# Two orders changed in a graph network kernel: VectorE's work on the keys, and TensorE's transposes of z

**Profile.** The page is one execution under the profiler, slowest core; times in us unless marked ns, Lnnn a source line. Parts: engine busy times, 40 slices in busy tenths (PEclk is TensorE's granted clock), DMA queues, the critical chain, the costliest instruction groups (busy, mean ns, idle before and its releaser), DMA issues.

```text
span 686.7 us, 11895 instructions
## 1 busy us (share of the span) xinstructions
PE 661.0 (96%) x4382; PEld 597.3 (87%) x4382; DVE 582.0 (85%) x1561; ACT 350.5 (51%) x683; POOL 205.9 (30%) x183
## 2 busy tenths in 40 slices
PE   8989999999999999999999999999999999999992
PEld 7778998989899898988989898898989889898871
DVE  5978889888898888889898888989888988888586
ACT  5554546455554744555474454547455464645321
POOL 0234133242513324241332424133242323323201
PEclk9999999999999999999999999999999999999997
DMA  8743331232333124232321423232142313100001
GB/s 292 140 114 49 106 78 47 86 99 64 77 107 79 47 62 113 74 77 85 79 68 62 109 78 77 65 101 68 63 100 86 76 48 103 37 1 32 1 1 61
DMA packets 75770, 53.43 MB, mean 78 GB/s; under 512 B 45248, under 2 KB 62528, under 8 KB 75712
## 3 DMA queue, kind: packets, MB, share of 16 engines
q1 hardware_dynamic: 75712, 52.66, 28.5%
HBM read 36.34 MB, written 8.39 MB: 65 GB/s over the span
## 4 chain that ended last, share of the span: by engine, by line
PE 86%; DVE 4%; ACT 2%; POOL 1%; issue 1%; POOLq 0%; ACTq 0%
PE bank L315 17%; PE bank L421 12%; PE bank L432 12%; PE bank L359 11%; PE bank L343 9%; PE bank L334 8%; PE bank L404 6%; PE bank L393 6%; PE bank L376 4%; PE bank L369 2%; POOL gy L1252 1%; DVE stats L843 1%; DVE x1T_lo L887 0%; DVE wide L892 0%; ACT HT L593 0%
## 5 line engine op out<-in xcount | busy, mean ns | idle before, releaser
L432 PE MATMUL bank<-W2T_hi,wide 128*128 128x256 f32 x512 | 93.4, 281 | 0.0
L616 ACT ACTIVATE r<-z 128x512 f32<-128x512 f32 x64 | 40.4, 631 | 100.0 <-DVE z L839 99.7
L1233 POOL TENSOR_TENSOR varp<-moments,eps_col 128x4 f32<-128x4 f32 x48 | 10.1, 210 | 270.2 <-DVE moments L852 270.2
L359 PE MATMUL bank<-W1T_hi,gy 128*128 128x512 f32 x256 | 83.3, 396 | 1.5 <-ACT gy L626 1.5
L432 PEld LDWEIGHTS bank<-W2T_hi,wide 128*128 128x128 f32 x512 | 79.8, 190 | 0.9 <-issue 0.2
L827 DVE SCALAR_TENSOR_TENSOR wide<-bank,Be,wide 128x256 fp32r<-128x256 f32 x128 | 54.0, 475 | 26.2 <-ACT wide L608 26.2
L608 ACT ACTIVATE wide<-bank,Be 128x256 fp32r<-128x256 f32 x128 | 53.8, 471 | 43.0 <-PE bank L315 41.2
L1252 POOL TENSOR_TENSOR gy<-y,gy 128x512 fp32r<-128x512 f32 x32 | 42.0, 1315 | 106.9 <-ACT gy L652 106.9
L432 PE MATMUL bank<-W2T_lo,wide 128*128 128x256 f32 x256 | 71.9, 281 | 0.0
L315 PE MATMUL bank<-gy,H 128*128 128x256 f32 x512 | 64.0, 284 | 3.0 <-POOL gy L1252 3.0
L315 PEld LDWEIGHTS bank<-gy,H 128*128 128x128 f32 x512 | 62.4, 192 | 3.4 <-issue 3.4
(11 more groups left out here) (139 smaller groups left out, 1610.4 us busy)
## 6 DMA issues: line engine op xcount, KB each, us to landing
adj_raw<-in_adj_dram SPq DMA_DIRECT2D x15, 1024.0 KB, 5.6
x_raw<-in_x_dram SPq DMA_DIRECT2D x16, 512.0 KB, 3.9
out_dram<-result SPq DMA_DIRECT2D x15, 512.0 KB, 3.2
row<-in_adj_dram SPq DMA_DIRECT2D x16, 256.0 KB, 4.2
maskrow<-in_nodemask_dram SPq DMA_DIRECT2D x16, 256.0 KB, 3.3
adj_raw<-in_adj_dram SPq DMA_DIRECT2D x4, 256.0 KB, 4.4
y<-in_L_gnn_W_dram SPq DMA_DIRECT2D x1, 512.0 KB, 8.5
v<-in_L_gnn_W_dram SPq DMA_DIRECT2D x1, 512.0 KB, 11.1
```

Of the source, the lines that this page charges most:

```text
L359: last = pe.matmul(bank[z_bank[c]][:, :], g[:, d, cols(c)], w[:, d, :], start=(d == 0 and g is gy_hi and w is W1T_hi), stop=(d == DB - 1 a ...
L432: last = pe.matmul(bank[y1_banks(b)[c // 2]][:, cols(c % 2, D)], s[:, k, cols(c)], w[:, k, :], start=(k == 0 and s is rT_hi and w is W2T_h ...
```

**Starting point.**

| | before |
|---|---|
| median of 3 runs | 688.63 us (688.51 to 688.98) |
| the profiled execution, its own time | 688.68 us |
| its span in the profile | 686.7 us |
| granted TensorE clock, mean | 0.991 |
| PE (TensorE matmul) busy | 661.0 us, 96% |
| DVE (VectorE) busy | 582.0 us, 85% |
| ACT (ScalarE) busy | 350.5 us, 51% |
| POOL (GpSimd) busy | 205.9 us, 30% |
| share of PE in the chain that ended last | 86% |

**Reference program.**

```python
def hypergraph_conv(x, adj, W, b):
    H = (adj != 0)
    w = adj[:, 0, :]
    Dn = 1 / (H @ w)                      # 0 where the sum is not positive
    Be = 1 / H.sum(axis=1)
    m = Be * (H.T @ (x @ W.T))
    return Dn * (H @ m) + b

# first layer
h = layer_norm(relu(hypergraph_conv(x, adj, W1, b1)), gamma, beta)
x = layernorm(x + (hypergraph_conv(h, adj, W2, b2) + x))
# second layer
q, k = split(x @ Wqk)
v = x @ Wv
agg = adj @ (k * mask)
w = (q * agg).sum(-1) * mask / sqrt(256)
out = layernorm(x + softmax(w, axis=nodes) * v)
```

**Change tried.** TensorE's transposes of z are put in another order. Before, they waited for all four row blocks of z and filled one bank after the other. After, they wait for three row blocks, put these into two banks, then wait for the fourth and add it to both; then come the other two banks. The scores' first block waits for the low halves of the keys one by one, each ahead of the first product that reads it. In VectorE's main loop both blocks of keys are masked first, then both low halves are made, and the last low half of rT comes behind them. The code for the last two graphs, outside of the loop, keeps VectorE's order.

```diff
             def transpose_z(b):
-                pe.wait_ge(z_ready, NB * b + NB)
-                for k in range(HB):
-                    for c in range(NB):
-                        last = pe.transpose(bank[rT_bank[k]][:, cols(c)], z[:, c, cols(k)], ident[:, :])
-                    last.then_inc(rT_filled, 1)
+
+                pe.wait_ge(z_ready, NB * b + NB - 1)
+                for pair in ((0, 1), (2, 3)):
+                    for k in pair:
+                        for c in range(NB - 1):
+                            pe.transpose(bank[rT_bank[k]][:, cols(c)], z[:, c, cols(k)], ident[:, :])
+                    if pair[0] == 0:
+                        pe.wait_ge(z_ready, NB * b + NB)
+                    for k in pair:
+                        pe.transpose(bank[rT_bank[k]][:, cols(NB - 1)], z[:, NB - 1, cols(k)], ident[:, :])\
+                            .then_inc(rT_filled, 1)
...
                     if c == 0:
                         pe.wait_ge(kT_hi_ready, DB * b + DB)
-                        pe.wait_ge(kT_lo_ready, DB * b + DB)
...
                         for d in range(DB):
+                            if c == 0 and t is kT_lo:
+                                pe.wait_ge(kT_lo_ready, DB * b + d + 1)
...
                 make_kT(i - 1, 0)
                 if first:
                     rT_low(i, 2)
+                make_kT(i - 1, 1)
                 kT_low(i - 1, 0)
-                make_kT(i - 1, 1)
+                kT_low(i - 1, 1)
                 if first:
                     rT_low(i, 3)
-                kT_low(i - 1, 1)
```

**Estimate beforehand.** TensorE was taken to bound the kernel, its matmuls busy 661.0 us of 686.7 us. Savings of 3.7 + 4.3 + 0.3 = 8.3 us gave 680.3 us, range 678.6 to 684.0 us.

**Outcome.** The edit saved 1.4% of the run time.

| | before | after |
|---|---|---|
| median | 688.81 us (688.51 to 689.16, 4 runs) | 679.07 us (677.67 to 679.74, 4 runs) |
| ratio | | 0.9859, 95% interval 0.9843 to 0.9875 |
| the profiled execution's span | 686.7 us | 677.1 us |
| PE busy | 661.0 us | 654.1 us |
| DVE busy | 582.0 us | 580.8 us |

The kernel is faster by 1.4%, 9.7 us, inside the forecast range. PE's count of matmuls is 4382 in both kernels although its busy time fell by 6.9 us: the shown durations of neighbouring matmuls overlap and one that has waited is shown longer, so the busy total is no measure of the work.

A forecast was written before the change was run, and what follows sets the result against it.

The forecast's parts named there:

- TensorE bounds the round: Main loop: TensorE's order of work is fixed, so removing a wait from its queue shortens the round unless another appears further on.
- z's wait: Ahead of z's transposes, TensorE idles for VectorE's last block of z; 3.7 us in 15 rounds, which should go entirely.
- The scores' wait: Ahead of the scores, the weight load idles 0.34 us; 0.25 to 0.34 us saved per round, 14 rounds, taken as 4.3 us.
- the 8.3 us of the sum: Whole kernel: 3.7 us for z, 4.3 us for the scores and 0.3 us for the last graph, giving 680.3 us.
- The times of the keys: VectorE's main loop: second mask at about 312.2 instead of 312.94, its high half ready near 313.6, last low half near 314.3.
- The scores' wait put down to the low halves of the keys: Ahead of the scores: VectorE's last low half ends at 315.02 and the load starts at 315.09, though the trace names no engine.
- VectorE's order frees the main loop, the split waits only the last graph: Scores: the earlier second mask readies the keys in the main loop; waits one by one remove the last graph's 0.3 us.
- The last graph's wait: Last graph, behind kT_lo: 0.3 us, which should go by the waits one by one.
- The displaced low half of rT: VectorE's main loop: it ends near 314.9, long before the fourth block of scores needs its bank.
- the later first bank: z's transposes: full after seven transposes instead of four, but ScalarE takes it up when eight would be done; nothing lost.
- the way to a slower kernel: Later first bank delays ScalarE's rT copies and the keys' high halves 0.4 us in 15 rounds; about 691 us; slower: chance 0.03.

**Why the prediction was right, and where it missed.**

The main cause: TensorE had two short waits in each round, one ahead of z's transposes, for VectorE's last block of z, and one ahead of the scores, for VectorE's last low half of the keys. Both are gone, and a round fell from 40.45 to 39.78 us. The larger share is the scores': VectorE's new order alone brought the round to 40.06 us (682.09 us, ratio 0.9909) and the scores' split waits alone to 40.02 us (682.56 us, 0.9908), and z's new order on top of either took the rest. Alone, z's new order left it at 40.44 us (687.57 us, 0.9997).

- **TensorE bounds the round, so a wait taken out shortens it.** It held for the whole change: no wait in the main loop took the place of the two. It did not hold for each wait by itself. The last low half of the keys hangs on x1's transposes, through ScalarE's and VectorE's copies, and not on z's: it started 8.15 us behind x1's transposes in the kernel before and 8.14 us behind them with z's order alone. With z's order alone the scores started 8.91 us after x1's transposes, to the hundredth as before, and their weight load's idle time grew from 0.34 to 0.57 us: the second wait swallowed what the first gave up. The forecast added the two terms without saying that the first is worth nothing without the second. Its sum came through only because both were made.
- **z's wait, 3.7 us in 15 rounds.** The wait measured 0.28 us between starts (1.28 to 1.00), 4.2 us in all. The second wait in the midst of the transposes takes 0.05 us back per round (1.70 to 1.75), and behind the main loop 0.2 us came back ahead of m2: from v to m2 it was 3.98 to 4.00 us in the four kernels whose transposes of z start early and 3.59 to 3.77 us in the other four. Net 3.2 us, close. The cause is the overlap: with the new order by pairs but the wait for all four blocks put first, the kernel took 681.79 us, and a round was 40.06 us long, the same as with VectorE's order alone. On top of the scores' part the early start gave 0.28 us a round and not 0.28 - 0.05, since the distance from v to the scores also fell, from 2.92 to 2.86 us on average; why, is not shown.
- **The scores' wait, 0.25 to 0.34 us in 14 rounds, 4.3 us.** This is the term that was mis-sized. It was taken, between its bounds, from the idle time printed beside the weight load, at most 0.34 us; between starts, from v's first load to the scores', the stage fell from 3.28 to 2.86 us, 0.42 us a round, 5.9 us in all. The difference is overlap: without a wait the scores' load starts 0.22 us after v's last pair of loads, which is shown 0.30 us long, so the printed idle time leaves out 0.08 us. The 1.6 us of this term, with 0.2 us more from the last graph and 0.5 us less from z's wait, are why the gain came out above the 8.3 us of the sum and the kernel 1.2 us below the forecast 680.3 us; that the misses partly cancel is luck.
- **The times of the keys.** Right to about 0.1 us. Counted from the start of x1's transposes, the forecast had the second mask begin at 6.0 us, its high half ready at 7.4 us and the last low half at 8.1 us; in the kernel after they are 308.49 - 302.53 = 5.96 us, 309.83 - 302.53 = 7.30 us and 310.56 - 302.53 = 8.03 us, and the scores start at 8.25 us.
- **The scores' wait put down to the low halves of the keys, though the profile named no engine ("issue").** Right: it went when the low halves came earlier and also when they were merely asked for later. The Trainium skill, Perfetto Trace Analysis, in its section Identifying Dependency Chains, says that an instruction which waits for several engines may have separate semaphore instructions put ahead of it. The first product of the scores does wait for ScalarE's high and VectorE's low halves. What this case shows is that the releaser's name was missing, for 5.0 us on the weight loads; that the separate instructions are the reason is not shown.
- **VectorE's order frees the main loop, the split waits only the last graph.** Half right. VectorE's order does free the main loop, but so do the split waits: z's order with split waits and VectorE's old order took 679.39 us (a round 39.80 us), z's order with VectorE's new one and a joint wait 678.90 us (39.78 us). Each alone is enough, and having both adds nothing that these runs can measure in the main loop. The last graph's wait, forecast at 0.3 us, was 0.5 us (3.37 to 2.86 us), and it does belong to the split waits: 0.4 us of idle time was left there whenever the wait was joint.
- **The displaced low half of rT and the later first bank cost nothing.** Right. The low half was begun at 310.48 and done at 311.16, 0.4 us after the scores' first load at 310.78, and the block of scores that needs its bank comes fourth. ScalarE took up the first bank 0.95 us after it had begun with x1T, as before (0.96 us), so the way to a slower kernel did not open.

**What to carry to other kernels.**

When the engine that sets the time has two waits in a row, ask for each what its end hangs on. If the second ends at a time that the first does not move, taking out the first alone gives nothing, and a trial of it by itself would wrongly discard it. Size a wait by the distance between the starts of the stages around it, not by the idle time printed beside a pipelined instruction. Before work is reordered on a busy engine, try asking for its result only at the first product that reads it, which here freed the same time. And compare the lengths of rounds as well as medians when the gain is near 1 us: here the clock alone moved single executions by 1.5 us.

**What the runs showed of the hardware.**

The kernel before, and z's order alone, ran at two levels about 1.5 us apart on the same chip: z's order alone took 687.31 to 687.64 us in six runs and 688.97 to 689.43 us in four. The traces show where. In the kernel before, after an idle time of 2.4 us ahead of the first m2, the granted clock was 0.50 (windows of the trace; the columns are the stretch, its length, busy time of PE, PEld, DVE, ACT and POOL, granted clock, DMA share, GB/s):

```profile
46.00:48.00 2.00, 2.00 (x11) 2.00 (x11) 1.90 (x8) 0.00 (x0) 0.00 (x0) 0.50 0.00 0
48.00:50.00 2.00, 2.00 (x14) 2.00 (x14) 1.02 (x4) 1.42 (x3) 0.00 (x0) 0.68 0.01 4
```

In the profiled execution of z's order alone, after the same idle time (2.41 us beside the load, 2.42 us in the kernel before), it stayed at 1.00:

```profile
46.00:48.00 2.00, 2.00 (x19) 2.00 (x19) 1.90 (x8) 0.32 (x1) 0.00 (x0) 1.00 0.00 0
48.00:50.00 2.00, 2.00 (x16) 1.92 (x16) 1.51 (x4) 1.91 (x5) 0.00 (x0) 1.00 0.01 4
```

So m2's 32 weight loads took 5.35 us in one and 3.83 us in the other:

```profile
45.25 5.35 PEld L315 LDWEIGHTS bank<-gy,H 128*128 128x128 f32 x32 [2.42 <-issue]
```

```profile
45.48 3.83 PEld L315 LDWEIGHTS bank<-gy,H 128*128 128x128 f32 x32 [2.41 <-issue]
```

The two values of the clock, 0.50 and 1.00, are 1.2 and 2.4 GHz. The Trainium skill, TensorE: Matmul & The Clock Gate, section What's actually happening, lists these two states, and the trace agrees: it records stretches at 0.50 and at 1.00 and none in between (0.68 is the mean of a window that holds both). The stretch at half clock stands in four of the eight profiled executions: the kernels before and after, the split waits alone, and z's order with the split waits. The other four have none there, among them VectorE's order alone (682.05 us in that execution). For the reader it means that the medians here carry up to 1.5 us of this; the lengths of the main loop's rounds do not, since in all eight the clock was at 1.00 through these 13 rounds, which is why the causes were read from them.
